# Resampling layer rebuilt on the two-head stream; copies ahead of exponentials in both streams; rotated layer's scores issued a step ahead

### Which function is being tuned?

```python
def _L2_xattn_ref(x, latents, mask, ...):          # x is ctx_1024, latents is layernorm(x)
    x = layer_norm(x, ln_x_w, ln_x_b)
    latents = layer_norm(latents, ln_l_w, ln_l_b)
    q = latents @ Wq                                # 256 -> 512, 8 heads of 64
    kv_input = jnp.concatenate([x, latents], axis=1)   # 512 + 512 keys
    k, v = jnp.split(kv_input @ Wkv, 2, axis=-1)
    q = l2norm(to_heads(q)) * q_scale
    k = l2norm(to_heads(k)) * k_scale
    sim = jnp.einsum('bhid,bhjd->bhij', q, k) * SCALE
    sim = jnp.where(full_mask, sim, max_neg)
    attn = jax.nn.softmax(sim, axis=-1)
    out = jnp.einsum('bhij,bhjd->bhid', attn, v)
    return layer_norm(out @ Wo, ln_o_w, ln_o_b)

# the rotated layer, L1_ffn: 16 heads of 64, causal, 512 tokens
q, k, v = (heads(xn @ w + b) for each of q, k, v)
q, k = _rope(q, theta), _rope(k, theta)
scores = jnp.where(causal, einsum('bhqd,bhkd->bhqk', q, k) * scale, -jnp.inf)
ctx = einsum('bhqk,bhkd->bhqd', softmax(scores), v)
attn_out = ctx @ o_w + o_b + xn                     # experts follow

x = x + jnp.tanh(g_ffn[1]) * _L1_ffn_ref(_layernorm(x), ...)
x = x + jnp.tanh(g_xattn[2]) * _L2_xattn_ref(ctx_1024, _layernorm(x), mask, ...)
```

### Which lines change?

Three things change. The resampling layer becomes a Stream of 64 steps (two heads by 128 queries by 1024 keys): the preparation of the next batch element and the output projection of an earlier one are jobs between the steps, laid out over 16 steps each; the first 16 steps hold only the preparation of the first element, and the last 16 only closing work. Its keys take one pair of score buffers (four banks), the ring the same two banks as in the rotated layer. Queries are no longer padded with zeros. The affine part of the two input norms moves from VectorE to ScalarE's copy out of PSUM. Second, with copies_first ScalarE does both copies of a step and then both exponentials, in both streams. Third, with lead=1 TensorE does the scores of step n + 1 at the head of step n, in the rotated layer only. The diff below leaves out the loads, the norms at the start and most deleted lines.

```diff
@@ -334,9 +334,9 @@
 
     HEADS, TURN_LAG, VALUES_LAG = 2, 2, 3
 
-    def __init__(self, s, nk, steps, first, tail, keys, jobs, probs=6, turned=4, biased=4):
+    def __init__(self, s, nk, steps, first, tail, keys, jobs, probs=6, turned=4, biased=4, by_vector=("proj",), lead=0, copies_first=False):
         self.nk, self.steps, self.first, self.end = nk, steps, first, steps + tail
-        self.keys, self.jobs = keys, jobs
+        self.keys, self.jobs, self.lead, self.copies_first = keys, jobs, lead, copies_first
         self.deep, self.width = nk // 512, min(nk, 512)
         self.pairs = 2 // self.deep
         self.scores = [s.ps(f"scores{i}", [P, nk]) for i in range(2 * self.pairs)]
@@ -356,7 +356,7 @@
             if self.alive(n - self.TURN_LAG):
                 for j in range(2):
                     order += [(("turned", 2 * (n - self.TURN_LAG) + j, h), "kept") for h in range(self.blocks(n - self.TURN_LAG))]
-            order += [(key, "taken" if key[0] in ("proj",) else "kept") for key in jobs(n)]
+            order += [(key, "taken" if key[0] in by_vector else "kept") for key in jobs(n)]
             for key, who in order:
                 count[who] += 1
                 self.use[key] = len(self.uses)
@@ -423,8 +423,8 @@
                 last.then_inc(self.valued, 1)
 
         for n in range(self.first, self.end):
-            if self.alive(n):
-                score(n)
+            if self.alive(n + self.lead):
+                score(n + self.lead)
             for j in range(2):
                 if self.alive(n - self.TURN_LAG):
                     turn(n - self.TURN_LAG, j)
@@ -456,11 +456,11 @@
                                  accum_out=self.sums[:, u % 8:u % 8 + 1]).then_inc(self.exped, 1)
 
         for n in range(self.first, self.end):
-            for j in range(2):
-                if self.alive(n - self.TURN_LAG):
-                    copy(n - self.TURN_LAG, j)
-                if self.alive(n):
-                    exp(n, j)
+            for what, j in ("c0", "c1", "e0", "e1") if self.copies_first else ("c0", "e0", "c1", "e1"):
+                if what == "c" and self.alive(n - self.TURN_LAG):
+                    copy(n - self.TURN_LAG, int(j))
+                if what == "e" and self.alive(n):
+                    exp(n, int(j))
             done = n - self.VALUES_LAG - 1
             if self.alive(done) and done % QT == QT - 1:
                 act.wait_ge(self.valued, done + 1)
@@ -1085,7 +1085,7 @@
 
     with ExitStack() as ctx:
         s = Scope(nc, ctx, "l1r")
-        st = Stream(s, S, steps, -11, 8, lambda n: (n % QT + 1) * P, jobs)
+        st = Stream(s, S, steps, -11, 8, lambda n: (n % QT + 1) * P, jobs, lead=1, copies_first=True)
         wqk = s.sb("wqk", [P, 2, DC, N])
         wv, wo = s.sb("wv", [P, DC, N]), s.sb("wo", [P, KO, D])
         cols, vcol, bo = s.sb("cols", [P, 2, 2 * G]), s.sb("vcol", [P, KO]), s.sb("bo", [1, D])
@@ -1747,230 +1747,339 @@
...
-    J_Q, J_K, J_V = 4, 4 + QT, 4 + QT + KT
-    J_QT = J_V + KT
-    J_KT = J_QT + HC
-    J_ATT = J_KT + 2 * HC
-    NJ = J_ATT + QT
+    SPAN = HC * QT
+    steps = B * SPAN
+    QS, KS, OS = 5, 7, 5
+    SETS = (("k", 0, 1), ("k", 1, 6), ("q", 0, 11))
+
+    def jobs(n):
+
+        b, at = n // SPAN + 1, n % SPAN
+        todo = []
+        if 0 <= b < B:
+            if at == 0:
+                todo += [("x", b, 0, c) for c in range(DC)]
+            if at == 2:
+                todo += [("x", b, 1, c) for c in range(DC)]
+            for i, (kind, half, start) in enumerate(SETS):
+                if at == start:
+                    todo += [("raw", b, i, q) for q in range(QT)]
+                if at == start + 4:
+                    todo += [("turn", b, i, c) for c in range(HC)]
+            todo += [("v", b, k, 0) for k, when in enumerate((2, 3, 3, 4, 7, 8, 9, 12)) if when == at]
+        if 2 <= b <= B + 1:
+            todo += [("proj", b - 2, q, 0) for q, when in enumerate((4, 7, 8, 9)) if when == at]
+        return todo
...
-        att = TurnedAttention(s, HD, KT * P, groups=HC, s_bufs=2, t_bufs=1, bias=True)
+        st = Stream(s, KT * P, steps, -SPAN, SPAN, lambda n: KT * P, jobs, probs=4, turned=4, biased=2, by_vector=(), copies_first=True)
...
+        raw, squares = s.sb("raw", [P, QT, N]), s.sb("squares", [P, N])
+        length = s.sb("length", [P, QT, H])
+        qT = [s.sb(f"q{i}", [P, S]) for i in range(QS)]
+        kT = [s.sb(f"k{i}", [P, KT * P]) for i in range(KS)]
+        v = [s.sb(f"v{i}", [P, KT, N]) for i in range(2)]
...
         @block.tensor
         def _(pe):
+
+            def job(key, t):
+                kind, b, i, c = key
+                if kind == "x":
+                    pe.wait_ge(in_ready, 2 * b + i + 1)
+                    for q in range(QT):
+                        last = nc.tensor.transpose(t[:, q * P:(q + 1) * P], kv_in[:, q, c * P:(c + 1) * P], core.ident[:])
+                elif kind == "raw":
+                    half = 1 if SETS[i][0] == "q" else SETS[i][1]
+                    k = half * QT + c
+                    if c == 0:
+                        pe.wait_ge(st.kept, st.count(("x", b, half, DC - 1)))
+                    for d in range(DC):
+                        last = nc.tensor.matmul(t[:], kvT[:, d, k * P:(k + 1) * P], wq[:, d, :] if SETS[i][0] == "q" else wkv[:, d, 0:N],
+                                                start=(d == 0), stop=(d == DC - 1))
+                elif kind == "turn":
+                    pe.wait_ge(unit, len(SETS) * b + i + 1)
+                    for q in range(QT):
+                        last = nc.tensor.transpose(t[:, q * P:(q + 1) * P], raw[:, q, c * P:(c + 1) * P], core.ident[:])
+                elif kind == "v":
+                    if i == QT:
+                        pe.wait_ge(st.kept, st.count(("x", b, 1, DC - 1)))
+                    for d in range(DC):
+                        last = nc.tensor.matmul(t[:], kvT[:, d, i * P:(i + 1) * P], wkv[:, d, N:2 * N], start=(d == 0), stop=(d == DC - 1))
+                else:
+                    if i == 0:
+                        pe.wait_ge(st.out_kept, HC * (b + 1))
+                    for d in range(HC):
+                        last = nc.tensor.matmul(t[:, 0:D], outT[(HC * b + d) % OS][:, i * P:(i + 1) * P], wo[:, d, :],
+                                                start=(d == 0), stop=(d == HC - 1))
+                return last
+
...
-            with pe.Fori(0, B) as b:
...
-                att.tensor(nc, pe, core, b,
-                           lambda c, j, q: q_own[:, j, c, q * P:(q + 1) * P], lambda c: kT[:, c, :],
-                           lambda c, j, t: v[:, t, c * P + j * HD:c * P + (j + 1) * HD])
...
+            st.tensor(nc, pe, core,
+                      lambda n, j: qT[n // QT % QS][64 * j:64 * j + 64, n % QT * P:(n % QT + 1) * P],
+                      lambda n, j: kT[n // QT % KS][64 * j:64 * j + 64, :],
+                      lambda n, j, t: v[n // SPAN % 2][:, t, n // QT % HC * P + 64 * j:n // QT % HC * P + 64 * j + 64],
+                      ready, values_ready, job)
...
         @block.scalar
         def _(act):
...
+            def job(key, t):
+                kind, b, i, c = key
+                if kind == "x":
+                    if b:
+                        act.wait_ge(st.filled, max(st.use["v", b - 1, KT - 1, 0], st.use["raw", b - 1, len(SETS) - 1, QT - 1]) + 1)
+                    return nc.scalar.activation(kvT[:, c, i * S:(i + 1) * S], t[:], ACT.Identity, bias=columns[:, 2 * i + 1, c:c + 1],
+                                                scale=columns[:, 2 * i, c:c + 1])
+                if kind == "raw":
+                    if len(SETS) * b + i:
+                        before = len(SETS) * b + i - 1
+                        act.wait_ge(st.filled, st.use["turn", before // len(SETS), before % len(SETS), HC - 1] + 1)
+                    return nc.scalar.activation(raw[:, c, :], t[:], ACT.Copy)
+                if kind == "turn":
+                    chunk = HC * b + c
+                    slots = QS if SETS[i][0] == "q" else KS
+                    if chunk >= slots:
+                        act.wait_ge(st.scored, 2 * QT * (chunk - slots + 1))
+                    dst = qT[chunk % QS][:] if SETS[i][0] == "q" else kT[chunk % KS][:, SETS[i][1] * S:(SETS[i][1] + 1) * S]
+                    which = 0 if SETS[i][0] == "q" else 1
+                    return nc.scalar.activation(dst, t[:], ACT.Identity, scale=scales[:, which:which + 1])
+                if kind == "v":
+                    if b >= 2:
+                        act.wait_ge(st.valued, SPAN * (b - 1))
+                    return nc.scalar.activation(v[b % 2][:, i, :], t[:], ACT.Copy)
+                if b:
+                    act.wait_ge(finished, b)
+                return nc.scalar.activation(y[:, i, :], t[:, 0:D], ACT.Copy)
+
+            def extra(n):
+                b, at = n // SPAN + 1, n % SPAN
+                for i, (kind, half, start) in enumerate(SETS):
```

(165 more changed lines are left out.)

157 lines of the change are left out of this document (47 added, 110 removed).

### Where does the old version spend its time?

One profiled execution on the slowest core, in us unless ns is written; L12 is line 12 of the kernel. 1 busy time (PEld: TensorE's weight loads), 2 busy tenths in 40 slices (PEclk: granted clock), 3 DMA queues, 4 the chain that ended last, 5 costly groups with the idle time before them and its releaser, 6 DMA issues. The chain is left out here.

```text
span 4948.8 us, 61312 instructions
## 1 busy us (share of the span) xinstructions
PE 3751.9 (76%) x21518; PEld 2066.2 (42%) x21518; DVE 2700.1 (55%) x6090; ACT 2129.3 (43%) x3737; POOL 673.7 (14%) x431
## 2 busy tenths in 40 slices
PE   5996999778889656625787888568937777876887
PEld 2433333335445345523555455458822122213444
DVE  3652677577877541225555555410038878885554
ACT  3552444344544301103444545212207666764554
POOL 0000100000000032240000000031133444451000
PEclk8997999889999769967999999679958888986887
DMA  3001000100000016641000000067723433441000
GB/s 128 1 1 38 1 1 1 36 1 1 1 1 1 7 62 196 220 122 33 1 6 1 6 1 1 1 224 281 273 89 119 139 128 126 143 139 43 1 0 17
DMA packets 149982, 320.16 MB, mean 65 GB/s; under 512 B 18519, under 2 KB 74120, under 8 KB 144712
## 3 DMA queue, kind: packets, MB, share of 16 engines
q1 hardware_dynamic: 125176, 172.61, 10.7%
q0 software_dynamic: 24528, 143.91, 8.3%
HBM read 277.66 MB, written 38.80 MB: 64 GB/s over the span
## 5 line engine op out<-in xcount | busy, mean ns | idle before, releaser
L2218 PE MATMUL l3x_rb<-l3x_tents,l3x_kv 128*32 128x512 f32 x2560 | 353.9, 655 | 189.8 <-ACT l3x_tents L2310 187.5
L2310 ACT ACTIVATE l3x_tents<-l3x_tents 128x2048 f32<-128x2048 f32 x240 | 454.8, 1915 | 4.6 <-DVE l3x_tents L2384 4.6
L2384 DVE TENSOR_SCALAR l3x_tents<-l3x_ixb,l3x_loc 128x2048 f32<-128x2048 f32 x320 | 418.5, 1355 | 34.4 <-DMA l3x_under<-spots 33.5
L2128 POOL TENSOR_SCALAR l3x_under<-l3x_under,l3x_bounds 128x512 f32<-128x512 f32 x80 | 309.1, 3865 | 336.0 <-DMA l3x_under<-spots 336.0
L308 DVE CUSTOM_DVE_ANT_0 l2x_biased<-l2x_scores,l2x_added 128x1024 f32<-128x1024 f32 x128 | 156.2, 1220 | 241.7 <-issue 234.1
L269 ACT ACTIVATE l2x_probs<-l2x_biased,l2x_neg_max 128x1024 f32<-128x1024 f32 x128 | 147.2, 1150 | 271.9 <-DVE l2x_neg_max L311 270.7
L840 ACT ACTIVATE lb_probs<-lb_tb,lb_mcol 128x512 f32<-128x512 f32 x256 | 175.0, 687 | 196.1 <-DVE lb_tb L910 107.6
L218 PE MATMUL l2x_scores<-l2x_kT,l2x_q_own 128*128 128x512 f32 x512 | 246.4, 606 | 6.9 <-ACT l2x_kT L1862 6.9
L894 DVE CUSTOM_DVE_ANT_0 lb_vb<-lb_vb,lb_added 128x512 f32<-128x512 f32 x256 | 176.0, 695 | 100.6 <-PE lb_vb L723 99.0
L2218 PEld LDWEIGHTS l3x_rb<-l3x_tents,l3x_kv 128*32 128x32 f32 x2560 | 63.0, 114 | 390.4 <-ACT l3x_tents L2310 259.4
L225 PE MATMUL l2x_probsT_ps<-core_ident,l2x_probs 128*128 128x128 f32 x1024 | 140.5, 282 | 112.3 <-ACT l2x_probsT L276 97.9
(11 more groups left out here) (560 smaller groups left out, 8267.2 us busy)
## 6 DMA issues: line engine op xcount, KB each, us to landing
l3x_ixb<-spots SPq DMA_DIRECT2D x80, 1024.0 KB, 4.9
l3x_under<-spots SPq DMA_DIRECT2D x320, 64.0 KB, 4.4
sent<-core_blank SPq DMA_DIRECT2D x1, 9984.0 KB, 31.7
l1e_xt<-sent SPq DMA_DIRECT2D x78, 128.0 KB, 4.4
made<-l1e_ys SPq DMA_DIRECT2D x78, 128.0 KB, 1.7
l2e_xt<-sent SPq DMA_DIRECT2D x39, 128.0 KB, 8.5
made<-l2e_ys SPq DMA_DIRECT2D x39, 128.0 KB, 1.7
setup_ctx<-in_ctx SPq DMA_DIRECT2D x1, 2048.0 KB, 8.5
```

The source lines that it names most:

```text
L2128: nc.gpsimd.tensor_scalar(under[u % IB][:], under[u % IB][:], bounds[:, 0:1], bounds[:, 1:2], ALU.max, ALU.min).then_inc(by_under, 1)
L2218: last = nc.tensor.matmul(t[32 * j:32 * (j + 1), :], kv[b % 2][:, n, HG * g + j, :], tents[u % TB][:, n, j, :], start=(n == 0), stop=False)
L2310: nc.scalar.activation(tents[u % TB][:, t].rearrange("p j q -> p (j q)"), tents[u % TB][:, t].rearrange("p j q -> p (j q)"), ACT.Relu).the ...
L2384: nc.vector.tensor_scalar(tents[u % TB][:, t].rearrange("p j q -> p (j q)"), ixb[u % IB][:].rearrange("p j q -> p (j q)"), loc[:, t:t + 1] ...
```

### What were the times without the change?

| what | value |
|---|---|
| median of 3 runs | 4960.53 us (4927.27 to 4961.01) |
| profiled execution, its own time | 4950.56 us |
| its span, and mean granted clock | 4948.8 us, 0.879 |
| TensorE (PE) busy | 3751.9 us, 76% |
| VectorE (DVE) busy | 2700.1 us, 55% |
| ScalarE (ACT) busy | 2129.3 us, 43% |
| GpSimd (POOL) busy | 673.7 us, 14% |
| rotated layer's stream | from about 1028 to 1660 us of the span |
| resampling layer, from its first transposes | from about 2262 to 3150 us |

### What did the forecast say?

The prediction took TensorE to bound both stretches. From 4960 us it took 134 for the resampling layer and 40 for waits in the rotated stream, giving 4786 us, with a range of 4715 to 4875.

### What happened to the run time?

Change in run time: -4.5%.

The changed kernel takes 4721.82 us (median of 4 runs, 4720.85 to 4731.26) against 4952.14 us for the kernel before, timed beside it (the three runs of the table above and one more); the ratio is 0.9545, with a 95% interval of 0.9528 to 0.9561. That is 4.5% less time. The span of the profiled execution went from 4948.8 to 4719.1 us.

What follows compares the result with a forecast made beforehand.

Steps and rivals of the forecast that it cites:

- TensorE as the limit: Both stretches: TensorE bounds them, busy 709 of the resampling layer's 888 us and 555 of the rotated stream's 632.
- the 102 us from the scores: Resampling layer: dropping the zero half of the queries takes about 102 us from TensorE, leaving 607.
- The separate phases, as one stream in which TensorE is busy for 0.88: Resampling layer: one 49 us preparation stays uncovered; the other 558 us of TensorE work run in the stream in 634 us.
- First preparation 80, closing 20, and 20 more for table loads and long closing steps of VectorE: Resampling layer: these times beside the 634 us stream make 754 us against 888, 134 saved.
- The rotated stream, 40 of 65 us of waits: Rotated stream: new order and lead give back about 40 us of waits for copies (36.3) and divided probabilities (28.5).
- The way to the other side: Resampling stream: one score-buffer pair and two-bank ring make steps 13.5 us instead of about 10, kernel near 5010; slower 0.03.

### Why was the prediction right, and where its steps missed?

The prediction was 4786 us, in a range of 4715 to 4875, with 0.93 for faster by over 1%. The kernel takes 4721.82 us: the direction is right and the time is inside the range, but only 7 us from its lower end, and that is in part luck. The forecast gain of 174 us was 56 us too small against the 4952 us timed beside the change, and 65 against the 4960 that the sum started from. By the spans, the resampling layer gave 50.7 us more than was forecast (184.7, not 134) and its start 25.2 that were not in the sum, while the rotated layer gave 23.5 less (16.5, not 40). Had that last step come true, the time would have been below the range: without the lead, where the rotated layer gives 41.4 us, the kernel takes 4702.37 us.

**Main cause of the outcome.** TensorE bounds the resampling layer, and the change takes away both work and waits of TensorE there: of 184.7 us (886.7 to 702.0), 89.6 are less busy time and 95 less idle time. Going from the old layer to the new one in three steps shows where they come from. First, ScalarE's copy of transposed probabilities stood behind an exponential that waited for maxima; the copy put ahead of the exponential in the kernel before, and nothing else changed, took 73.5 us from the layer (886.7 to 813.2) and 79.5 us from the kernel (4873.81 against 4953.32 us). Second, the new structure with copies first but with score products over all 128 rows (each head then gets the sum of two heads' scores) takes 779.1 us, 34 less than 813.2. TensorE's busy time is about the same in both (707.6 and 702.6 us), so what these 34 us hold is less waiting: TensorE waits 45.2 us for divided probabilities in the old structure and 1.9 in the new one. Which part of the new structure (two-head steps, the preparation cut into jobs, norm work moved off VectorE, steps written out in place of a loop) removes it was not tried by itself. Third, score products with 64 rows each, two at once, take the last 77 us (779.1 to 702.0). These shares hold for this order of steps: with the old order of copies put back into the finished kernel alone the layer takes 723.9 us, so there the order of copies is worth 21.9 us and not 73.5, and all the rest without it 162.8. Ahead of the layer's first transposes another 25 us are gone (119.0 to 93.8).

**TensorE as the limit, and the 102 us from the scores.** This was right for the scores: their busy time fell by 109.7 us (246.4 to 136.7). TensorE's total in the layer was to fall to 607 us and fell to 619.5, by 89.6 us, as other groups grew: the key and value projections from 110.5 to 122.5 us, the attention's transposes and values products from 278.1 to 285.1. Why they grew is open. In time the 64-row products are worth 77 us, measured with all 128 rows put back; with longer steps TensorE waits less.

**The separate phases, as one stream in which TensorE is busy for 0.88.** This term was mis-sized. It put the stream at 634 us; from first to last scores it takes 590.6. The work in it was put at 558 us and is 543.1: the sum took only the first preparation off the layer's total, and some 22 us of TensorE's work come after the last scores, where the sum had a closing term as well. The busy share is 0.92, and TensorE never stops while no jobs run (busy 102.85 of 103.00 us). The 0.88 was read from a stream that still had the old order of copies; with that order put back here, the stream takes 612.2 us with a share of 0.90, so the order is about half of the difference. The reason given beside the term, that preparation would vanish under attention, failed: with the preparation taken out from under attention again, the kernel takes 4721.13 us, the same. TensorE has some 50 us of work in a preparation wherever it is put, and the 16 us that it waits inside one (67.35 us in all) are exchanged for waits on the ring, the two PSUM banks that jobs and transposes share.

**First preparation 80, closing 20, and 20 more for table loads and long closing steps of VectorE.** The first two measured 65.9 (2222.1 to 2288.0) and 45.5 (2878.6 to 2924.1), and the extra is inside the stream; 80 was too much and 20 for the closing too little. All together the layer was put at 754 and took 702.0 us.

**The layer's start.** It was left out of the sum: 25 us. From VectorE's last addition to x in the layer ahead to the first transposes it takes 22.9 us, and took 48.1. The timelines show what lies between: in the kernel before VectorE waited 23.1 us for the weights, cleared the padded queries in 3.47 us and ran three norms and two affine parts before the first transpose; the changed kernel starts its statistics without the weights, clears no padding, normalizes only the first half of its input before the first transposes and leaves the affine part to ScalarE's copy. No run tried these one by one.

**The rotated stream, 40 of 65 us of waits.** This step failed: the stream, with copies first and scores a step ahead, got 16.5 us shorter (678.6 to 662.1), not 40. The two waits that the step named did go, from 64.8 to 1.6 us, but the step counted no new wait in their place. With the copies first and no lead the stream gets 41.4 us shorter (637.2) and the kernel takes 4702.37 us. The lead asks for a group's rotated keys one step earlier, before VectorE has them; TensorE waits 56.2 us for them against 7.8 without the lead, the granted clock was 0.50 to 0.59 over the 3 us after each of these 13 waits (0.50 is 1.2 of 2.4 GHz), and the stream loses 24.9 us again.

**The way to the other side**, a chain of 13.5 us a step, did not come about: a step takes 6.0 us without jobs, and 169.7 / 16 = 10.6 us with them.

### What carries over to other kernels?

In an engine's queue, what frees another engine's buffer goes ahead of what waits for a third engine: one exchange of two instructions was worth 73.5 of 887 us in the old structure of the resampling layer and 41.4 of 679 in the rotated layer, and 21.9 of 724 in the new structure, so its worth has to be read in the kernel that it goes into. Before work is moved under other work, look at which engine both need; the gain can't exceed the idle time of that engine in the moved part (16 of 67 us here for each preparation, and new waits took it). Issuing work a step ahead pays only if its inputs are ready a step earlier too; take the producer's schedule along with the lead, or leave the lead out.

### What did the runs show of the hardware?

A wait can cost TensorE more than its length: after a wait of 3.71 us for rotated keys the granted clock stood at 0.50 for the next 3 us and a record of 512 columns took 1.22 instead of 0.592 us. After all 13 such waits, the shortest of 2.45 us, the clock over the next 3 us was 0.50 to 0.59. Waits of 1.5 to 2.53 us in the same stretch, in the kernel without the lead, were followed by a clock of 1.00 in 6 of 14 cases. Over 1028 to 1640 us of the rotated stretch the granted clock was 0.93 with the lead and 0.97 without it. That the records of side-by-side products are as long as those of 128 rows (655 and 606 ns on average) was no surprise, but it hides the gain from anyone who reads mean durations: it shows only in the group's busy time, 136.7 against 246.4 us.
